# A transformer block on one core: the MLP stage written out chunk by chunk, with the next chunk's projection between its two products

**Trace summary.** The page is one execution under the profiler, slowest core; times in us unless marked ns, Lnnn a source line. Parts: engine busy times, 40 slices in busy tenths (PEclk is TensorE's granted clock), DMA queues, the critical chain, the costliest instruction groups (busy, mean ns, idle before and its releaser), DMA issues. The chain is left out here.

```text
span 2640.6 us, 37611 instructions
## 1 busy us (share of the span) xinstructions
PE 2055.0 (78%) x11670; PEld 1097.2 (42%) x11671; DVE 1144.9 (43%) x2172; ACT 1505.1 (57%) x1919; POOL 765.7 (29%) x574
## 2 busy tenths in 40 slices
PE   5666200079999999999999976777674999999980
PEld 2434100023332233222222224455443888888870
DVE  5888677655322222112111102344434555555553
ACT  3555311159999999999999961221221444444430
POOL 2444266410000000000000002232322677777764
PEclk9888655559999999999999988888886999999995
DMA  3111155534333322222222221010101333232314
GB/s 69 64 64 56 40 169 170 174 84 102 87 82 72 76 70 69 70 63 74 66 62 63 68 69 47 32 40 32 56 16 42 92 93 92 91 93 90 95 61 126
DMA packets 122577, 203.09 MB, mean 77 GB/s; under 512 B 22385, under 2 KB 46193, under 8 KB 122482
## 3 DMA queue, kind: packets, MB, share of 16 engines
q1 hardware_dynamic: 111730, 180.83, 24.8%
q10 hardware_dynamic: 8448, 12.58, 1.3%
q0 software_dynamic: 2304, 8.39, 0.9%
HBM read 147.23 MB, written 46.14 MB: 73 GB/s over the span
## 5 line engine op out<-in xcount | busy, mean ns | idle before, releaser
L893 ACT ACTIVATE ex<-ps_s 128x1024 f32<-128x1024 f32 (+3 forms) x1152 | 984.5, 1133 | 64.7 <-DVE ps_s L956 51.3
L926 PE MATMUL ps_o<-ex,vx 128*32 128x512 f32 (+3 forms) x4608 | 582.7, 578 | 0.4 <-ACT ex L893 0.4
L909 PE MATMUL ps_s<-qs,ks 48*128 48x512 f32 (+3 forms) x2304 | 502.4, 480 | 62.2 <-DMA ks<-rows_scratch 39.9
L909 PEld LDWEIGHTS ps_s<-qs,ks 48*128 48x128 f32 x2304 | 215.4, 187 | 627.0 <-ACT ex L893 454.0
L956 DVE TENSOR_TENSOR ps_s<-ps_s,causal 128x256 f32<-128x256 f32 x256 | 102.5, 430 | 732.5 <-PE ps_s L909 732.5
L1148 POOL DMA_DIRECT2D xc<-in_x x1 | 0.9, 948 | 1033.2 <-POOLq L794 1033.2
L1697 DVE SCALAR_TENSOR_TENSOR y<-ps_yy,comb,y 128x256 f32 x480 | 199.1, 477 | 153.0 <-issue 149.4
L1629 POOL TENSOR_TENSOR wl<-raw,wh 128x768 fp32r<-128x768 f32 x122 | 226.2, 1854 | 24.0 <-ACT wh L1604 23.9
L1635 POOL TENSOR_TENSOR hlo<-hh,hhi 128x512 fp32r<-128x512 f32 x120 | 155.9, 1300 | 143.8 <-ACT hhi L1615 143.8
L1611 ACT ACTIVATE sg<-ps_g 128x512 f32<-128x512 f32 x120 | 71.9, 599 | 185.3 <-PE ps_u L1649 185.3
L663 PE MATMUL ps_ct<-ident,stage 128*128 128x128 f32 x64 | 17.8, 434 | 176.8 <-POOL stage L626 176.8
(11 more groups left out here) (196 smaller groups left out, 3087.4 us busy)
## 6 DMA issues: line engine op xcount, KB each, us to landing
ks<-rows_scratch SPq DMA_DIRECT2D x288, 192.0 KB, 3.4
raw<-in_experts_w SPq DMA_DIRECT2D x122, 384.0 KB, 3.0
rows_scratch<-high SPq DMA_DIRECT2D x64, 256.0 KB
qs<-rows_scratch SPq DMA_DIRECT2D x64, 192.0 KB, 4.3
qkt_scratch<-qkt ACTq DMA_DIRECT2D x8, 1024.0 KB, 4.2
qk_in<-qkt_scratch SPq DMA_DIRECT2D x16, 512.0 KB, 4.0
rows_scratch<-low SPq DMA_DIRECT2D x32, 256.0 KB
xin<-in_x SPq DMA_DIRECT2D x8, 512.0 KB, 4.6
```

Source lines behind the costliest of these rows:

```text
L893: s.activation(ex[step % ERING][:, 2 * p:2 * p + 2, off:], ps_s[u % SRING][:, :, off:], ACT.Exp, scale=DH ** -0.5 / QSCALE).then_inc(s_ex, 1)
L909: ins = t_.matmul(ps_s[u % SRING][:, i, off:], ks[s % KRING][lo:lo + SROWS, p, j * P:(j + 1) * P], qs[n % 2][lo:lo + SROWS, p, off:], star ...
L926: ins = t_.matmul(ps_o[n % 2][h * VW:(h + 1) * VW, off:], vx[:, kb, head, :], ex[step % ERING][:, h, off:], start=opens(step), stop=closes ...
```

**Starting point.**

| what | value |
|---|---|
| time, median of 3 runs (lowest to highest) | 2645.25 us (2643.36 to 2647.99) |
| the profiled execution: its own time | 2642.24 us |
| the profiled execution: its span | 2640.6 us, mean granted TensorE clock 0.884 |
| busy over the span: TensorE, VectorE, ScalarE, GpSimd | 78%, 43%, 57%, 29% |
| the MLP stage: first load issued, first load of the next stage issued | 1571.96 us, 2027.97 us |
| starts of the first product in chunks 0, 1, 7 | 1596.95, 1646.33, 1965.16 us |
| end of the last second product | 1999.98 us |

**Computes.**

```python
# T = 4096 tokens, D = 256, 16 heads, 32 experts, top 6
def _L0_attn_ref(x, ...):
    ...                                              # attention -> out [T, D]
    out = out @ out_w + out_b
    x1 = out + residual                              # residual is the normalised input
    h = _layernorm(x1, ln2_g, ln2_b)
    h = gelu(h @ mlp_w1 + mlp_b1) @ mlp_w2 + mlp_b2  # 256 -> 1024 -> 256
    return x1 + h

def _L0_ffn_ref(hidden, ...):
    routing = softmax(hidden @ router_weight.T)
    top = top_k(routing + e_score_bias, 6)
    ...                                              # experts, weighted by the normalised routing
x = x + _layernorm(_L0_attn_ref(_layernorm(x), ...))   # "x2" of the kernel
x = x + _layernorm(_L0_ffn_ref(_layernorm(x), ...))    # _layernorm(x) here is "x3" of the kernel
```

**Change tried.** Every engine's loop over the chunks is written out. The attention output is read in place instead of through a copy (`atts`). The projection gets a bank of its own, `ps_p`, half a chunk at a time, and `x1` gets two buffers; the counts of the experts move to the bank of the logits. TensorE projects chunk c+1 between the two products of chunk c, with the transposes for the router of chunk c-1 between the two halves, and transposes the norm of chunk c+1 right after the second product of chunk c. VectorE makes the norm of chunk c+2 ahead of the routing of chunk c. `Norm` is unchanged.

```diff
-        atts = sb("atts", [P, KT, CH])
-        x1 = sb("x1", [P, TPC, D])
+        x1 = [sb(f"x1_{i}", [P, TPC, D]) for i in range(2)]
+        ps_p = psum("ps_p", [P, HT, D])
-        ps_c = psum("ps_c", [P, CH])
+        ps_c = ps_r[:, TPC * NE:TPC * NE + NE]
...
 # TensorE
-            def project(c):
-                pe.wait_ge(s_in, 32 * (c + 1))
-                pe.wait_ge(s_mlp, c)
-                for t in range(TPC):
+            def project(c, h):
+                if HALVES * c + h >= 1:
+                    pe.wait_ge(s_x1, HALVES * c + h)
+                for i in range(HT):
+                    lo = c * CH + (h * HT + i) * P
                     for k in range(KT):
-                        ins = t_.matmul(ps_y[:, t, :], atts[:, k, t * P:(t + 1) * P], out_w[:, k, :],
+                        ins = t_.matmul(ps_p[:, i, :], att[:, k, lo:lo + P], out_w[:, k, :],
...
-            mlp(0)
-            with pe.Fori(0, NCH - 1) as c:
-                project(c + 1)
-                turn_norm(c + 1)
-                mlp(c + 1, between=lambda: router(c))
-                count(c)
+            for c in range(NCH):
+                first_product(c)
+                if c + 1 < NCH:
+                    project(c + 1, 0)
+                if c >= 1:
+                    turn_x3(c - 1)
+                if c + 1 < NCH:
+                    project(c + 1, 1)
+                if c >= 1:
+                    router(c - 1)
+                second_product(c)
+                if c >= 1:
+                    count(c - 1)
+                if c + 1 < NCH:
+                    turn_norm(c + 1)
+            turn_x3(NCH - 1)
             router(NCH - 1)
             count(NCH - 1)
...
 # VectorE
-            def before_mlp(st, c, nth):
-                dve.wait_ge(s_nm, c)
+            def before_mlp(c):
                 dve.wait_ge(s_x0b, c + 1)
-                dve.wait_ge(s_y1, c + 1)
-                v.tensor_tensor(x1[:, :, :], ps_y[:, :, :], x0c[:, :, :], ALU.add).then_inc(s_x1, 1)
+                if c >= 2:
+                    dve.wait_ge(s_nm, c - 1)
+                for h in range(HALVES):
+                    part = slice(h * HT, (h + 1) * HT)
+                    dve.wait_ge(s_y1, HALVES * c + h + 1)
+                    v.tensor_tensor(x1[c % 2][:, part, :], ps_p[:, :, :], x0c[:, part, :], ALU.add).then_inc(s_x1, 1)
...
-            with dve.Fori(0, NCH - 1) as c:
-                after_mlp(st, c, NORMS * c + 1)
-                before_mlp(st, c + 1, NORMS * c + 2)
-                route(st, c, NORMS * c + 3)
+            before_mlp(1)
+            for c in range(NCH):
+                after_mlp(c)
+                norm_x3(c)
+                if c >= 1:
+                    keep_counts(c - 1)
+                if c + 2 < NCH:
+                    before_mlp(c + 2)
+                route(c)
+            keep_counts(NCH - 1)
```

More of the change, by code:

```diff
@@ L1031, in mlp_phase @@
 def mlp_phase(nc, a, keep):
-    NORMS = 3
-    NORM_STEPS = 2
-    STEPS = 20
+    HALVES = 2
+    HT = TPC // HALVES
     with ExitStack() as ctx:
@@ L1118, in mlp_phase @@
         x2_dram = a["x2"].rearrange("(c t p) d -> c p t d", t=TPC, p=P)
-        x3h, x3l, comb = keep["x3h"], keep["x3l"], keep["comb"]
+        att, x3h, x3l, comb = keep["att"], keep["x3h"], keep["x3l"], keep["comb"]
         ident = keep["ident"]
@@ L1124, in row_of @@
             return x[:, :].rearrange("p (a d) -> p a d", a=1).to_broadcast([P, TPC, D])
+        order = [("in", 0), ("in", 1)]
+        for c in range(NCH):
+            order += [("mlp", c), ("x3", c)] + ([("in", c + 2)] if c + 2 < NCH else [])
+        nth = {which: n for n, which in enumerate(order)}
         @block.sync
@@ L1129, in load @@
             def load(c):
-                sp.dma_start(atts[:, :, :], keep["att"][:, :, bass.ds(c * CH, CH)]).then_inc(s_in, 16)
-                sp.dma_start(x0c[:, :, :], x0_dram[bass.ds(c, 1)].rearrange("a p t d -> p (a t) d")).then_inc(s_in, 16)
+                sp.dma_start(x0c[:, :, :], x0_dram[c]).then_inc(s_in, 16)
             load(0)
@@ L1139, in _ @@
                 sp.dma_start(to[:], src).then_inc(s_late, 16)
-            with sp.Fori(1, NCH) as c:
-                sp.wait_ge(s_x1, c)
+            for c in range(1, NCH):
+                sp.wait_ge(s_x1, HALVES * c)
                 load(c)
@@ L1150, in _, with first_norm @@
             pool.wait_ge(s_const2, 1)
-            def first_bias(c):
-                pool.wait_ge(s_in, 32 * (c + 1))
+            def first_norm(c):
+                pool.wait_ge(s_in, 16 * (c + 1))
                 g.tensor_tensor(x0c[:, :, :], x0c[:, :, :], row_of(out_b), ALU.add).then_inc(s_x0b, 1)
+                norm.root(nc, pool, nth["in", c])
             def second_bias(c):
                 pool.wait_ge(s_ln2, c + 1)
-                g.tensor_tensor(x1[:, :, :], x1[:, :, :], row_of(bias2), ALU.add).then_inc(s_x1b, 1)
+                g.tensor_tensor(x1[c % 2][:, :, :], x1[c % 2][:, :, :], row_of(bias2), ALU.add).then_inc(s_x1b, 1)
             def residual(c):
@@ L1165, in residual, with keep_x2 @@
                 g.tensor_tensor(xc[:, :, :], xc[:, :, :], wide[:, :, :], ALU.add).then_inc(s_x2, 1)
+            def keep_x2(c):
                 pool.wait_ge(s_x2, c + 1)
-                pool.dma_start(x2_dram[bass.ds(c, 1)].rearrange("a p t d -> p (a t) d"), xc[:, :, :]).then_inc(s_x2out, 16)
+                pool.dma_start(x2_dram[c], xc[:, :, :]).then_inc(s_x2out, 16)
             def low(c):
                 pool.wait_ge(s_hi, c + 1)
[L1173 to L1181, removed]
-                residual(c)
-                norm.root(nc, pool, NORMS * c + 2)
-                norm.root(nc, pool, NORMS * c + 3)
-                second_bias(c + 1)
-                low(c)
[L1188 to L1194, removed]
+                g.tensor_tensor(x3l[:, :, c * CH:(c + 1) * CH], turned[:, :, :],
+                                x3h[:, :, c * CH:(c + 1) * CH].bitcast(F32), ALU.subtract).then_inc(s_lo, 1)
+            for c in range(2):
+                first_norm(c)
+                second_bias(c)
+            for c in range(NCH):
+                norm.root(nc, pool, nth["mlp", c])
+                residual(c)
+                norm.root(nc, pool, nth["x3", c])
+                keep_x2(c)
+                if c + 2 < NCH:
+                    first_norm(c + 2)
+                    second_bias(c + 2)
+                low(c)
+                if c + 1 < NCH:
+                    pool.wait_ge(s_x2out, 16 * (c + 1))
+                    pool.wait_ge(s_x3, c + 1)
+                    pool.dma_start(xc[:, :, :], x_dram[c + 1]).then_inc(s_xin, 16)
             pool.wait_ge(s_x2out, 16 * NCH)
@@ L1202, in copy_norm @@
             def copy_norm(c):
-                act.wait_ge(s_y1, c + 1)
                 act.wait_ge(s_t2, c + 1)
@@ L1211, in hidden @@
             def hidden(c):
-                act.wait_ge(s_y2, c)
+                if c >= 1:
+                    act.wait_ge(s_y2, c)
                 for f in range(FT):
@@ L1218, in copy_x3 @@
             def copy_x3(c):
-                act.wait_ge(s_lo, c)
-                act.wait_ge(s_lg, c)
+                if c >= 1:
+                    act.wait_ge(s_lo, c)
+                    act.wait_ge(s_lg, c)
                 act.wait_ge(s_t3, c + 1)
                 s.activation(turned[:, :, :], ps_t[:, :, :], ACT.Copy).then_inc(s_c3, 1)
-                s.activation(x3h[:, :, bass.ds(c * CH, CH)], ps_t[:, :, :], ACT.Copy).then_inc(s_hi, 1)
+                s.activation(x3h[:, :, c * CH:(c + 1) * CH], ps_t[:, :, :], ACT.Copy).then_inc(s_hi, 1)
             def exponentials(c):
@@ L1228, in exponentials @@
                 s.activation(rwt[:, :, :], lg[:, :, :], ACT.Exp).then_inc(s_lexp, 1)
[L1230 to L1237, removed]
+            for c in range(NCH):
+                copy_norm(c)
+                if c == 0:
+                    act.wait_ge(s_late, 16 * NLATE)
+                hidden(c)
+                if c >= 1:
+                    copy_x3(c - 1)
+                    exponentials(c - 1)
             copy_x3(NCH - 1)
@@ L1264, in turn_norm, with first_product @@
                 pe.wait_ge(s_ln2, c + 1)
-                if not isinstance(c, int) or c >= 2:
+                if c >= 2:
                     pe.wait_ge(s_hi, c - 1)
                 turn(wide_in, s_t2)
-            def mlp(c, between=None):
+            def first_product(c):
                 pe.wait_ge(s_c2, c + 1)
                 for f in range(FT):
-                    pe.wait_ge(s_gelu, FT * c + (f - 1 if f >= 2 else 0))
+                    if FT * c + f >= 2:
+                        pe.wait_ge(s_gelu, FT * c + f - 1)
                     for k in range(KT):
@@ L1278, in mlp, with second_product @@
                     ins.then_inc(s_h, 1)
-                if between:
-                    between()
-                pe.wait_ge(s_x1, c + 1)
+            def second_product(c):
+                if c >= 1:
+                    pe.wait_ge(s_mlp, c)
```

(85 more changed lines are left out.)

**Outcome.** Faster: a run takes 3.8% less time than it did.

The changed kernel takes 2545.39 us (median of 4 runs, 2541.74 to 2547.34) against 2645.85 us (4 runs): ratio 0.962, 95% interval 0.9608 to 0.9632. Its profiled execution took 2541.74 us, with a span of 2539.9 us and a mean granted TensorE clock of 0.897 (0.884 before).

A forecast was written before the change was run, and what follows sets the result against it. A chain between engines, not TensorE alone, was taken to set the 53.5 us chunk period; at most likely 39 us, seven periods save about 14 us each, some 98, with start and tail nearly unchanged: 2547 us, range 2530 to 2570.

The forecast's parts named there:

- The two waits leave the chain: Between second product and next first product: TensorE's waits for the sum (2.04 us) and the norm (7.70 us) come off the chain.
- the copy wait stays: Before the next first product: ScalarE's 2.96 us copy remains; straight code may drop its 1.28 us table load, leaving 1.7 to 3.
- The period: One chunk, first product to first product: 37.5 to 43 us, most likely 39, instead of 53.5.
- most of its terms: Period's parts: first product 13.7 to 16.9 us, projection 3.7, router 1.9, second product 14.06, counts 0.4, plus transposes and copy.
- full clock: First product: its 32 records at about 0.43 us each could take 13.7 us, instead of 15.7 to 16.9.
- The clock should hold: TensorE over the new chunk: the clock should hold, part of the reason for a most likely period of 39 us.
- the longest idle shrinks: TensorE's idle time in a chunk: its longest stretch gets shorter, given as a reason for the 39 us period.
- VectorE barely keeps up: Expert selection on VectorE: ends 35 to 36 us after the previous second product, barely ahead of the counts.
- The feared way to a slower kernel: Selection holds the counts, making a serial VectorE and GpSimd chain over 54 us per chunk; about 2660 us; chance of slower 0.03.
- 98 us in all: Seven chunk periods: each saves about 14 us, some 98 us together.
- start and tail as before: Outside the seven periods: the last chunk's missing projection, the start and the tail take nearly the same time.
- the projection no longer needs the sum: Projection of the next chunk: it need not wait for the sum to free the bank, a wait of 2.04 us.

**Why the prediction was right, and where a size was off.**

**The main cause.** The gain is the order: the projection and the norm of the next chunk are no longer between the second product of one chunk and the first product of the next. In a typical chunk TensorE waited 2.04 us there for the sum and 7.70 us for the norm; both waits are gone, and a chunk takes 37.76 us instead of 53.53. With the order alone put back and the rest of the change kept, the kernel took 2657.4 us, slower than before (2645.8); with the next norm made ahead of the MLP's, but the projection still behind the second product, 2616.6 us; with the projection between the products 2545.4 us. With the code written out and the projection in the banks of the second product both times, the old order took 2629.3 us and the new one 2541.2: 88 us for the order. Part of this comes through TensorE's clock. Over the seven periods TensorE's same 1033 records took 273.57 us at a mean clock of 0.87 before and 249.46 at 0.99 after, so 24 of the 105 us saved there are shorter records, and 81 are idle time.

**The two waits leave the chain, the copy wait stays.** This held. The copy wait fell from 2.96 to 1.54 us, because straight code dropped a table load of 1.28 us, as the prediction allowed. In the loop ScalarE loaded a table ahead of each copy; written out, it goes from the exponentials to the copy with no load. This agrees with the Trainium skill, page "ScalarE: Activation LUTs", section "Table sets: the hidden batching unit", by which cheap functions such as identity are in every set. With the code written out but the order and the banks as before, the kernel took 2629.3 us: about 17 us are not the order's.

**The period, 37.5 to 43 us, most likely 39.** It was 37.76 us, at the lower end. Most of its terms held, and full clock was the right case: the first product took 14.5 us, of which 0.40 is a wait for Gelu's table load that the prediction did not have, and the transposes 1.09; the copy wait, put at 1.7 to 3 us, was 1.54. The halves of the projection wait for nothing in this chunk, since the router's transposes cover VectorE's add of the first half.

**The clock should hold.** It did, at 1.00 through the chunk, where it had been 0.50 through the copy wait and 0.82 over the first product. The prediction's reason, that the longest idle shrinks, is not the whole of it. With TensorE kept busy in the old order in the waits for the norm and for the copy, the first product took 14.0 us, but the fall moved to the second product (15.5 us or more), and the kernel took 2634.7 us. In the changed order the projection also fills the wait of 1.20 us between the router's transposes and its logits. In the last chunk, which has no projection to put there, the wait is back (1.19 us) and the second product takes 15.54 us. That the wait alone does it is not shown: the projection's work is missing there too. The Trainium skill, page "TensorE: Matmul & The Clock Gate", section "Part 1: The HAM clock gate (the "warmup" mystery)", says that "the default state is throttled, and activity releases the throttle"; these runs agree, with 0.50 behind the wait of 7.70 us and 1.00 in the chunk without it.

**VectorE barely keeps up.** It was foreseen that the selection ends 35 to 36 us after the previous second product, just ahead of the counts. It ends 36.0 us after it (1668.65 to 1704.62), 1.7 us before the counts start. The feared way to a slower kernel, that the selection holds up the counts and makes one serial chain of over 54 us per chunk, did not come about, but little room is left.

**98 us in all, start and tail as before: 2547 us.** The seven periods saved 105 us, 7 more than predicted, and 4.6 us came back in the expert stage, whose code is unchanged; why is open. So the total of 100.5 us lies closer to the prediction than its terms do, and that is luck. The term that was off is the period: it was set at 39 us, 1.2 too long for the same chunk (37.76) and 1.4 for the mean period (37.59). Two smaller errors: the saving of one chunk, 14.5 us by the prediction's own terms (53.5 less 39), was taken as 14, and the chunk that stood for all of them took 53.53 us before, where the mean was 52.60.

**The bank of its own.** The prediction says that the projection no longer needs the sum; the change gives it a bank of its own for that. The order does it without the bank: with the projection in the banks of the second product, in the new order, the kernel took 2541.2 us. In the old order the half-chunk bank even costs time, because its second half waits 4.43 us for VectorE: the kernel took 2657.4 us with it and 2629.3 without, and 23.6 of these 28 us lie in the seven periods.

**What to carry to other kernels.**

Where a chain over several engines ends in front of the engine that does most of the work, move the next round's share of it into the stretch in which that engine works, and read from the other engines' rows whether they finish in time; here they did with 1.7 us to spare. A buffer of its own was not needed here, and split in halves behind a busy reader it cost more than sharing. Filling idle time to hold a clock can move the fall to another stretch of the round, so look at the whole round before counting it as a gain.

**What the runs showed of the hardware.**

In the kernel before, with products added in the waits for the norm and for the copy, TensorE's granted clock fell to 0.50 in the second product of every chunk of the loop, although the first product had run at full clock (14.0 us); ahead of the fall came a wait of 1.20 us and the router's sixteen records of 32 columns. In the changed kernel the same sixteen records follow the projection without a wait, and the clock stays at 1.00.

VectorE's instructions grew long beside GpSimd's, and this is part of why its selection ends late: in the changed kernel the four scalings of the x3 norm took 4.23 us while GpSimd added a bias (2.35 us), and 1.45 us in the last chunk, where it had none to add. Two steps of the routing ahead of the selection, the scaling of the router's weights and the adding of the score bias, took 1.14 and 2.32 us beside GpSimd's, and 0.29 us each in the last chunk.
